# Self attention in a decoder: value products of two key tiles given together, with four sets of probabilities

### What is the reference?

```python
def _L0_attn_ref(x, w_attn, w_proj):                     # causal
    q, k, v = jnp.split(x @ w_attn.T, 3, axis=2)         # each to (b, 16 heads, 512, 16)
    att = jnp.einsum('bhqd,bhkd->bhqk', q, k) / jnp.sqrt(jnp.float32(D))
    att = jax.nn.softmax(jnp.where(causal[None, None], att, -jnp.inf), axis=-1)
    return merge(jnp.einsum('bhqk,bhkd->bhqd', att, v)) @ w_proj.T

def _L1_attn_ref(x, qkv_w, proj_w, proj_b, q_norm_w, k_norm_w):   # no mask
    q, k = _rmsnorm(q, q_norm_w), _rmsnorm(k, k_norm_w)
    attn = jax.nn.softmax(jnp.einsum('bnhd,bmhd->bhnm', q * scale, k), axis=-1)
    return merge(jnp.einsum('bhnm,bmhd->bnhd', attn, v)) @ proj_w.T + proj_b

x = x + _L0_attn_ref(_layernorm(x), ...)
...
x = x + _L1_attn_ref(_layernorm(x), ...)
...
```

### What was edited?

The value products of key tiles j = 0 and 1 are both given during j = 2, and those of j = 2 and 3 during j = 0 of the next step, where before each was given during the following key tile. There are four sets of probabilities in place of three (causal) and two (the other). Sizes, number and operands of the products stay.

```diff
-    PROBS = 3 if causal else 2
+    PAIRED = True
+    PROBS = 4 if PAIRED else 3
...
                             if h == (3 if causal and j == 0 else 1) and (n, j) != (0, 0):
-                                with_values(*((n, j - 1) if j else (n - 1, TT - 1)))
+                                if not PAIRED:
+                                    with_values(*((n, j - 1) if j else (n - 1, TT - 1)))
+                                elif j % 2 == 0:
+                                    for back in (2, 1):
+                                        with_values(*((n, j - back) if j else (n - 1, TT - back)))
                         for use in chunk(b, g, j):
                             side_work(*use)
-                with_values(N - 1, TT - 1)
+                for back in ((2, 1) if PAIRED else (1,)):
+                    with_values(N - 1, TT - back)
                 for use in closing:
                     side_work(*use)
```

### What did one profiled run look like?

The page is one execution under the profiler, slowest core; times in us unless marked ns, Lnnn a source line. Parts: engine busy times, 40 slices in busy tenths (PEclk is TensorE's granted clock), DMA queues, the critical chain, the costliest instruction groups (busy, mean ns, idle before and its releaser), DMA issues. The chain is left out here.

```text
span 2460.5 us, 43406 instructions
## 1 busy us (share of the span) xinstructions
PE 2217.1 (90%) x13480; PEld 1390.6 (57%) x13481; DVE 1407.9 (57%) x3651; ACT 1184.3 (48%) x2803; POOL 823.4 (33%) x976
## 2 busy tenths in 40 slices
PE   7899998788986799899999999889985899999998
PEld 5344443354645566533333333345553799999997
DVE  4676776335864443577777777366655534343443
ACT  1666666523542563277777777523323433333332
POOL 3333333244432321333332321055431433333333
PEclk8999999899998899999999999999998999999999
DMA  6344434113220410323333333100009122222221
GB/s 163 105 134 130 137 126 129 48 48 129 90 80 34 114 42 1 97 82 99 105 104 95 104 100 100 56 10 10 9 19 381 51 34 36 34 36 34 36 34 23
DMA packets 160820, 196.94 MB, mean 80 GB/s; under 512 B 27238, under 2 KB 121104, under 8 KB 160528
## 3 DMA queue, kind: packets, MB, share of 16 engines
q1 hardware_dynamic: 145008, 175.47, 22.6%
q0 software_dynamic: 13680, 17.84, 4.4%
q10 hardware_dynamic: 1968, 1.60, 0.5%
HBM read 124.83 MB, written 70.12 MB: 79 GB/s over the span
## 5 line engine op out<-in xcount | busy, mean ns | idle before, releaser
L510 ACT ACTIVATE self_probs<-self_score_ps 128x512 f32<-128x512 f32 (+3 forms) x1024 | 472.3, 516 | 245.8 <-PE self_score_ps L878 240.9
L678 DVE TENSOR_REDUCE self_neg_max<-self_max_ps 128x1 f32<-128x512 f32 x512 | 328.2, 684 | 121.6 <-PE self_max_ps L867 117.8
L867 PE MATMUL self_max_ps<-self_k_stack,self_q_stack 96*128 96x512 bf16 (+3 forms) x1024 | 344.1, 343 | 42.1 <-DVE self_neg_max L675 30.6
L878 PE MATMUL self_score_ps<-self_q_stack,self_k_stack 99*128 99x512 bf16 (+3 forms) x1024 | 337.3, 344 | 14.6 <-ACT self_probs L510 13.3
L2784 ACT ACTIVATE x_stream<-experts_up_ps,experts_bias_now 128x128 f32<-128x128 f32 x568 | 161.9, 368 | 351.9 <-PE experts_up_ps L2996 351.9
L675 DVE CUSTOM_DVE_ANT_0 self_masked<-self_max_ps,self_later 128x256 f32<-128x256 f32 (+3 forms) x512 | 229.2, 487 | 120.8 <-PE self_max_ps L867 98.6
L2996 PEld LDWEIGHTS experts_up_ps<-experts_tileT,x_stream 128*128 128x128 f32 x2272 | 267.4, 194 | 5.2 <-issue 1.6
L2996 PE MATMUL experts_up_ps<-experts_tileT,x_stream 128*128 128x128 f32 x2272 | 267.8, 277 | 1.3 <-DVE x_stream L2906 1.3
L3006 PE MATMUL experts_down_ps<-experts_down,x_stream 128*128 x1136 | 256.8, 379 | 0.0
L893 PE MATMUL self_out_ps<-self_probs,self_values 128*32 128x512 f32 (+3 forms) x2048 | 234.3, 530 | 12.6 <-POOL self_probs L366 6.5
L878 PEld LDWEIGHTS self_score_ps<-self_q_stack,self_k_stack 99*128 99x128 bf16 x1024 | 98.2, 98 | 253.9 <-ACT self_probs L510 184.5
(11 more groups left out here) (338 smaller groups left out, 3730.4 us busy)
## 6 DMA issues: line engine op xcount, KB each, us to landing
self_parts_dram<-self_parts SPq DMA_DIRECT2D x64, 384.0 KB, 2.7
self_q_stack<-self_parts_dram SPq DMA_DIRECT2D x384, 64.0 KB, 2.3
self_k_stack<-self_parts_dram SPq DMA_DIRECT2D x360, 64.0 KB, 2.3
self_out_dram<-self_o_raw SPq DMA_DIRECT2D x60, 256.0 KB, 2.1
crossx_out_dram<-crossx_o_raw SPq DMA_DIRECT2D x16, 512.0 KB, 2.7
experts_up<-moe_up_dram SPq DMA_DIRECT2D x8, 1024.0 KB, 9.2
experts_down<-moe_down_dram SPq DMA_DIRECT2D x8, 1024.0 KB, 10.5
self_o_now<-self_out_dram SPq DMA_DIRECT2D x30, 256.0 KB
```

The source lines that it names most:

```text
L510: act.activation(probs[:, GH * ((4 * n + j) % PROBS) + h, 0:w], score_ps[:, (16 * n + i) % 3, 0:w], ACT.Exp).then_inc(exp_done, 1)
L678: dve.tensor_reduce(neg_max[:, n % 2, t, h:h + 1], max_ps[:, i % 2, 0:w], AX, ALU.max, negate=True).then_inc(max_read, 1)
L867: last = pe.matmul(max_ps[:, i % 2, 0:w], q_stack[0:ROWS, h, P * t:P * t + P], k_stack[0:ROWS, h, 0:w], start=True, stop=True)
L878: last = pe.matmul(score_ps[:, m % 3, 0:w], k_stack[0:KROWS, head, P * j:P * j + P], q_stack[0:KROWS, head, S - w:S], start=True, stop=True)
```

### What were the times without the change?

| what | value |
|---|---|
| measured time, median of 3 | 2469.56 us |
| span of the profiled execution | 2460.5 us |
| TensorE busy, whole span | 2217.1 us (90%) |
| VectorE busy | 1407.9 us (57%) |
| ScalarE busy | 1184.3 us (48%) |
| first to last value product (both stages) | 67.6 to 1577.1 us |
| causal stage, 100 to 300 us: TensorE, VectorE, ScalarE busy | 181.34, 138.97, 131.81 us |
| second stage, 1300 to 1500 us: TensorE, VectorE, ScalarE busy | 196.16, 148.53, 154.41 us |
| granted clock of TensorE there | 1.00 in both stretches |
| maximum of one tile on VectorE (line 678), mean | 684 ns |
| probabilities of one tile on ScalarE (line 510), mean | 516 ns |

### Did it help?

Slower: a run takes 1.4% more time than it did.

The kernel takes 2504.48 us after the change, 2467.38 us before it in the same comparison, medians of four executions each: some 37 us slower. The ratio, 1.0141 with an interval of 1.0118 to 1.0164, is taken from fast runs alone and leaves out one execution after the change, which took 3706.33 us at a granted clock of 0.552. The time lies just above the range given.

A forecast was written before the change was run, and what follows sets the result against it. The prediction took TensorE to bound the loop in the two self attentions, with VectorE limited to two maximum banks. 48 us added against 43 us saved gave 5 us slower: 2474 us, range 2446 to 2500 us.

The forecast's parts named there:

- 48 us added: Both self attentions: VectorE runs dry, odd key tiles lack a value block; 32 us in the second, 16 us in the causal.
- 43 us saved: Both self attentions: entering and leaving value products 13 us each, GpSimd waits 11 us, output copy and ScalarE waits about 6 us.
- 0.25 us of added waiting for each pair: Causal attention, odd key tiles: four maximum tiles without a value block, narrower tiles; some 0.25 us a pair, 16 us.
- 8 us of gain: Causal attention as a whole: predicted to gain about 8 us.
- 13 us of loss: Second self attention as a whole: predicted to lose 13 us.
- 32 us added and 19 saved: Second attention: VectorE's pace and side work, nearer 0.5 us a pair, add 32; saved 13 on value products, about 6 on waits.
- estimate: 0.2: Value products on TensorE: entering 0.09 us and as much for leaving, about 0.2 us saved for each pair, 64 pairs per attention.
- estimate: half: Causal attention: value products' waits for GpSimd's clearing, 15.8 and 6.5 us in 400 us; half disappear, 11 us.

### Why the prediction named the right side and the wrong size

**The side was right, partly by luck, and so was the kind of wait.** The forecast of 5 us slower was the difference of 48 us added and 43 us saved, so that small errors decided its sign, and it had the causal attention gain. It said that key tiles that lose their value products leave TensorE waiting for VectorE, which has two banks of maximum tiles; the traces show that wait. The change made the kernel 37 us slower (2467.38 to 2504.48 us). The main cause is the place of one VectorE operation of the causal attention, the cutting of a remainder (a projected tile less the copy that ScalarE has made of it), which the prediction does not name: with that operation moved behind two more maxima, pairs and all else kept, the kernel takes 2473.7 us where the kernel before takes 2469.61 us, and 4 us of the loss are left. The remainder stands between the second and the third maximum of four odd key tiles of each batch row, and it waits itself for ScalarE's copy. In the place looked at, the passage with it took 4.11 us before the change, with a value block of 1.00 us inside, and 4.11 us after it, with none: VectorE's chain sets that time, and the value block, given one key tile later, came on top. TensorE's wait at the end of the chain grew from 0.73 to 1.34 us. With the remainder moved the passage took 2.92 us.

**The causal attention was priced wrongly.** The prediction took 0.25 us of added waiting for each pair there, 16 us in all, from VectorE's pace with narrow tiles, and expected 8 us of gain. It lost 24 us. The failed step is this price, "some 0.25 us": it was put in as a small average on every pair, where the loss sits in the key tiles with a remainder (ScalarE's copy, then 0.69 us on VectorE, then the maxima behind it). At all 26 of them TensorE's wait for VectorE grew, from 0.71 to 0.75 us before to 0.91 to 1.81 us after, though the passage had lost its value block. In the wider half of these places that block is 1.00 us; in the narrower half it is 0.58 us, and there the passage, up to the first maximum tile of the next key tile, took 2.27 us before (326.64 to 328.91 us) and after (352.97 to 355.24 us). For 13 of each that makes some 20 us given away, an estimate from one place of each kind. The Trainium skill says in "Perfetto Trace Analysis", section "Tensor Engine Instruction (MATMUL, LD_WEIGHTS)", that ScalarE and VectorE take their instructions strictly in order. The trace agrees: a maximum tile that TensorE started at 344.56 us was taken at 346.22 us, behind the remainder.

With the remainder moved, the causal attention ended 8.8 us earlier than before the change (first store of the next stage at 541.6 us, before 550.4), near the gain of 8 us that was forecast. But the same move with single value blocks brought 6.4 of these by itself (544.0 us), so that little of it is shown to come from the pairs.

**The lower clock had no place in the sum.** In the causal attention from 70 to 430 us TensorE was granted 1.00 before the change and 0.96 after it: full clock, 2.4 GHz, with nine spells at 1.2 GHz. Each of them began within 2 us of the end of one of the 26 waits. In the stretch that begins with the end of the 1.34 us wait the granted clock was 0.79 (346 to 354 us), in the 28 us ahead 1.00:

```profile
318.00:346.00 28.00, 26.25 (x178) 14.32 (x177) 17.72 (x70) 17.57 (x45) 9.09 (x18) 1.00 0.44 144
346.00:354.00 8.00, 6.87 (x36) 2.78 (x36) 4.00 (x18) 2.50 (x8) 1.27 (x2) 0.79 0.01 3
```

(Stretch, then PE, PEld, DVE, ACT, POOL busy us and counts, granted clock, DMA share, GB/s.) With the remainder cut later it was 1.00 again from 70 to 430 us. The 0.96 is about 14 us of full clock lost, but from 430 us to the first store of the next stage the kernel before lost about 16 us (0.87 over 120.4 us) and the kernel after 9 us (0.94 over 144.3 us). So of the 24 us some 7 are clock by this count, beside 16 us by which TensorE waited longer for VectorE (27.2 to 43.2 us), and no run separated the clock from the waits that go with it. The Trainium skill describes in "TensorE: Matmul & The Clock Gate", section "HAM oscillation — how this bites in real kernels", a kernel in which each wait of TensorE lets the next group start at the low clock. The trace agrees in part: here the waits are for VectorE in place of a transfer, and only nine of the 26 had a spell at 1.2 GHz behind them.

**The second attention came out nearly as priced.** Expected were 13 us of loss; pairs there alone, with four sets of probabilities, made 8 us (2477.73 against 2469.61 us), and the trace of the change 10.9 us. The cause named, VectorE's pace in a run of maximum tiles, is borne out: with maxima over half the keys (423 instead of 684 ns) pairs were 7 us faster than single blocks, 2456.86 against 2463.8 us. The terms of that sum, 32 us added and 19 saved, were not measured one by one.

**The savings were real but bought nothing in the change as made.** A pair saves 0.24 us of TensorE at 512 columns (estimate: 0.2), and the waits for GpSimd's clearing in the causal attention fell from 22.3 to 5.1 us in 400 us (estimate: half). TensorE met VectorE sooner instead: in the same 400 us its waits for maxima and those of its weight loads rose from 88.6 to 144.9 us together.

**What was not the cause.** In the causal attention four sets of probabilities cost nothing: with them and single blocks it ended as before (first store of the next stage at 549.8 us, before 550.4). Nor was it the long block: with the two value blocks split but still in the same key tile the kernel took 2509.58 us. What stays open is the 4.7 us by which the unchanged stretch between the attentions is longer in the trace after. It varied nearly as much in other runs (503.6 us before, 507.1 us with pairs in the second attention only), and its granted clock was 0.95 before and 0.94 in these two, which is about the size of the difference; why the clock differed is not shown.

### What carries over to other kernels?

A block of TensorE work that waits for nobody also fills time in which other engines empty TensorE's banks. Where these engines set the pace, taking the block out saves nothing there and adds its whole length where it goes. Before moving it, look at what those engines do in the place it leaves, operation by operation and in their order, above all for one that itself waits for a third engine; an average price for each loop turn misses it. When a move has laid bare such a wait, try to move the waiting operation too: here that left 4 of 37 us.

### What was not expected of the hardware?

Waits of 0.71 to 0.75 us, four in a batch row, left the granted clock at 1.00 from 70 to 430 us; with waits of 0.91 to 1.81 us at the same 26 places it was 0.96, and with the remainder cut later, and no wait for VectorE over 0.71 us there, it was 1.00. And making an operation cheaper turned the sign of another change: pairs cost 8 us with maxima of 684 ns and won 7 us with maxima of 423 ns.
